# Queries and keys projected from two float32r parts, values projected first

**Profile.** One profiled execution on the slowest core, in us unless ns is written; L12 is line 12 of the kernel. 1 busy time (PEld: TensorE's weight loads), 2 busy tenths in 40 slices (PEclk: granted clock), 3 DMA queues, 4 the chain that ended last, 5 costly groups with the idle time before them and its releaser, 6 DMA issues. The chain is left out here.

```text
span 3175.5 us, 86868 instructions
## 1 busy us (share of the span) xinstructions
PE 2838.8 (89%) x27710; PEld 2091.0 (66%) x27710; DVE 2232.8 (70%) x6033; ACT 1998.1 (63%) x3650; POOL 1530.4 (48%) x1770
## 2 busy tenths in 40 slices
PE   8779999999999999999999999999999977883683
PEld 8746666668666666776666668766666766782462
DVE  7747777768577776877777758777777668886410
ACT  6437777756577776657777756677776658880230
POOL 0245555426355552455555515455553237782586
PEclk9859999989899999999999979999999899995796
DMA  9433333302233332023333311333332001223243
GB/s 339 163 70 86 85 85 85 87 9 40 59 88 82 89 83 65 5 49 86 85 85 85 87 32 17 69 88 85 86 85 72 2 3 32 55 63 41 49 70 32
DMA packets 210774, 228.47 MB, mean 72 GB/s; under 512 B 53928, under 2 KB 196094, under 8 KB 210558
## 3 DMA queue, kind: packets, MB, share of 16 engines
q1 hardware_dynamic: 198968, 216.92, 27.9%
q0 software_dynamic: 11264, 8.66, 2.1%
q10 hardware_dynamic: 326, 0.15, 0.0%
HBM read 50.70 MB, written 17.51 MB: 21 GB/s over the span
## 5 line engine op out<-in xcount | busy, mean ns | idle before, releaser
L1035 DVE TENSOR_REDUCE negmax<-ps 99x4 f32<-99x792 f32 x1024 | 1005.5, 982 | 262.7 <-PE ps L738 257.1
L579 ACT ACTIVATE probs<-ps 99x792 f32<-99x792 f32 x1024 | 847.9, 828 | 338.0 <-PE ps L725 309.6
L725 PE MATMUL ps<-Q,K 49*99 49x198 f32 x4096 | 451.6, 300 | 64.8 <-ACT probs L579 60.2
L782 PE MATMUL ps<-probs,V 99*32 99x198 f32 (+1 forms) x8192 | 472.3, 350 | 0.0
L725 PEld LDWEIGHTS ps<-Q,K 49*99 49x99 f32 x4096 | 265.2, 166 | 231.3 <-ACT probs L579 106.0
L738 PE MATMUL ps<-K,Q 48*99 48x198 f32 x4096 | 377.8, 263 | 10.9 <-DVE negmax L1035 7.8
L478 POOL CAST hi<-xqk 128x396 fp32r<-128x396 f32 x256 | 132.9, 519 | 510.6 <-ACT xqk L558 501.1
L738 PEld LDWEIGHTS ps<-K,Q 48*99 48x99 f32 x4096 | 272.0, 167 | 25.6 <-DVE negmax L1035 14.7
L782 PEld LDWEIGHTS ps<-probs,V 99*32 99x32 f32 (+1 forms) x8192 | 220.8, 112 | 101.4 <-issue 5.1
L480 POOL TENSOR_TENSOR lo<-xqk,hi 128x396 fp32r<-128x396 f32 x256 | 268.0, 1047 | 20.5
L906 PEld LDWEIGHTS ps<-wfc,hid 128*99 128x99 f32 x2048 | 237.4, 167 | 33.5 <-issue 17.7
(11 more groups left out here) (243 smaller groups left out, 5514.8 us busy)
## 6 DMA issues: line engine op xcount, KB each, us to landing
Q<-hi SPq DMA_DIRECT2D x512, 99.0 KB, 3.3
K<-hi SPq DMA_DIRECT2D x512, 99.0 KB, 3.5
xt<-in_x SPq DMA_DIRECT2D x16, 2352.0 KB, 9.8
Q<-lo SPq DMA_DIRECT2D x256, 99.0 KB, 3.5
K<-lo SPq DMA_DIRECT2D x256, 99.0 KB, 3.5
out_dram<-h SPq DMA_DIRECT2D x64, 98.0 KB
table<-r_g SPq DMA_DIRECT2D x64, 98.0 KB
Q<-mT SPq DMA_DIRECT2D x256, 6.2 KB
```

The costliest lines, as they stand in the source:

```text
L579: act.activation(probs[:, 2 * g:2 * g + 2, :], ps[0:R, 0:2, 0:2 * W], ACT.Exp, scale=SCALE).then_inc(probs_ready, 1)
L725: last = pe.matmul(ps[0:R, o, t * W:(t + 1) * W], K[rows, b, c, im * W + t * R:im * W + (t + 1) * R], Q[rows, b, c, im * W:(im + 1) * W], ...
L782: last = pe.matmul(ps[32 * i:32 * i + 32, 4, c * W:(c + 1) * W], V[0:rows_k, b, im * 2 + tk, hd, :], probs[0:rows_k, im * HEADS + hd, tk * ...
L1035: dve.tensor_reduce(negmax[:, im, :, :, c].rearrange("p t o -> p o t"), ps[0:R, 2:4, 0:2 * W].rearrange("p o (t c) -> p o t c", t=2), AX.X ...
```

**Old kernel.**

| | before |
|---|---|
| median of 3 runs | 3168.5 us (3164.99 to 3178.24) |
| the profiled execution | 3177.3 us |
| its span | 3175.5 us |
| PE busy (matmuls) | 2838.8 us, 89% |
| DVE busy | 2232.8 us, 70% |
| ACT busy | 1998.1 us, 63% |
| POOL busy | 1530.4 us, 48% |
| PE busy in 400 to 500 us (attention) | 97.16 us of 100.00 |
| DVE, ACT, POOL busy there | 76.02, 72.15, 52.57 us |

**Computes.**

```python
for i in range(DEPTH):                                   # 4
    y = layernorm(h, ln1_w[i], ln1_b[i])
    qkv = (y @ qkv_w[i] + qkv_b[i]).reshape(B, NTOK, 3, HEADS, hd)
    q, k, v = (qkv[0], qkv[1], qkv[2])                   # after a transpose; 8 heads of 16
    attn = jax.nn.softmax(jnp.einsum('bhnd,bhmd->bhnm', q, k) * scale, axis=-1)
    o = jnp.einsum('bhnm,bhmd->bhnd', attn, v)
    h = h + (o @ proj_w[i] + proj_b[i])
    y = jax.nn.gelu(layernorm(h, ln2_w[i], ln2_b[i]) @ fc1_w[i] + fc1_b[i])
    h = h + (y @ fc2_w[i] + fc2_b[i])
```

**Modification.** The two weights for queries and keys and the turned y are each split into a float32r part and the rest, and each projection becomes three float32r matmuls in place of one float32 matmul. ScalarE copies the turned y twice, as float32 for the values and rounded to float32r; VectorE subtracts the rounded one from PSUM. Values are projected first, then queries, then keys, and the key projection is read out at the start of the next slot. GpSimd writes the centred y in place.

```diff
 # GpSimd, a slot
+if "kload" in on and "tail" in on:
+    parts(n + 2, 1, k_loaded)
 if "norm" in on:
-    norm(n + 4, k + 4)
+    deviation(n + 4)
+    centre(n + 4, k + 4)       # now waits for the turned y of pair n + 3, writes y
+if "norm" in on:
+    scale(n + 4, k + 4)        # y in place
 if "project" in on:
-    both_parts(n + 3)
+    parts(n + 3, 0, q_loaded)
 # ScalarE
 def normed(n):
     act.wait_ge(yT_ps, n + 1)
     wait(act, v_ps, n)
+    wait(act, y_parts, n)
     act.activation(yT[:, :], ps[:, 5, 0:W2], ACT.Copy).then_inc(yT_ready, 1)
+    wait(act, qk_ps, n * 2)
+    act.activation(y_hi[:, :], ps[:, 5, 0:W2], ACT.Copy).then_inc(y_hi_ready, 1)
 # ScalarE, a slot
 exps(n, 0, on)
+if "kload" in on and "tail" in on:
+    projected(n + 2, 1)
...
 exps(n, 3, on)
+exps(n, 4, on)
 if "project" in on:
-    projected(n + 3, 0)
-exps(n, 4, on)
+    values(n + 3, b3)
...
 exps(n, 6, on)
 if "project" in on:
-    projected(n + 3, 1)
+    projected(n + 3, 0)
 exps(n, 7, on)
-if "project" in on:
-    values(n + 3, b3)
 # TensorE
 def project(n, i):
     if i == 0:
-        pe.wait_ge(yT_ready, n + 1)
+        pe.wait_ge(v_ready, n + 1)
     else:
         pe.wait_ge(x_ready, n * 2 + 1)
-    pe.matmul(ps[:, 5, 0:W2], wqkv[:, i * D:(i + 1) * D], yT[:, :], start=True, stop=True).then_inc(qk_ps, 1)
+    cut = slice(i * D, (i + 1) * D)
+    pe.matmul(ps[:, 5, 0:W2], w_hi[:, cut], y_hi[:, :], start=True, stop=False)
+    pe.matmul(ps[:, 5, 0:W2], w_hi[:, cut], y_lo[:, :], start=False, stop=False)
+    pe.matmul(ps[:, 5, 0:W2], w_lo[:, cut], y_hi[:, :], start=False, stop=True).then_inc(qk_ps, 1)
 def project_v(n):
-    pe.wait_ge(x_ready, n * 2 + 2)
+    pe.wait_ge(yT_ready, n + 1)
+    pe.wait_ge(y_parts, n + 1)
 # TensorE, a slot
 group(3)
 if "project" in on:
-    project(n + 3, 0)
+    project_v(n + 3)
...
 group(5)
 if "project" in on:
-    project(n + 3, 1)
+    project(n + 3, 0)
...
 group(7)
 if "project" in on:
-    project_v(n + 3)
+    project(n + 3, 1)
 # VectorE
+def y_low(n):
+    wait(dve, qk_ps, n * 2)
+    dve.wait_ge(y_hi_ready, n + 1)
+    dve.tensor_tensor(y_lo[:, :], ps[:, 5, 0:W2], y_hi[:, :].bitcast(f32), ALU.subtract).then_inc(y_parts, 1)
 # VectorE, a slot
 if "maxima" in on:
     row_max(n + 1, 3)
+if "project" in on:
+    y_low(n + 3)
 if "tail" in on:
     residual(n - 1, k - 1, 0)
 # VectorE, MLP step p
 mlp_residual(p)
 if p + 2 < PAIRS:
     mlp_bias(p + 2)
+if more and p in TURNS:
+    y_low(n1 + TURNS[p])
 # TensorE, MLP step p
 if p - 1 in TURNS:
-    project(n1 + TURNS[p - 1], 0)
+    project_v(n1 + TURNS[p - 1])
...
 if p - 2 in TURNS:
-    project_v(n1 + TURNS[p - 2])
+    project(n1 + TURNS[p - 2], 0)
...
-if p - 1 in TURNS:
-    project(n1 + TURNS[p - 1], 1)
+if p - 2 in TURNS:
+    project(n1 + TURNS[p - 2], 1)
```

More of the change, by code:

```diff
@@ L244, in build @@
             row = sb("brow", [1, D])
-            wqkv = sb("wqkv", [128, 3 * D])
+            wv = sb("wv", [128, D])
             wproj = sb("wproj", [128, D])
@@ L262, in build @@
             rstd = sb("rstd", [R, 4])
-            xc = sb("xc", [R, 4, D])
             y = sb("y", [R, 4, D])
             yT = sb("yT", [128, W2])
+            y_hi = sb("y_hi", [128, W2], f32r)
+            y_lo = sb("y_lo", [128, W2], f32r)
+            w_hi = sb("wqk_hi", [128, 2 * D], f32r)
+            w_lo = sb("wqk_lo", [128, 2 * D], f32r)
             xqk = sb("xqk", [128, 2, W2])
@@ L296, in build @@
             yT_ps, yT_ready = sem("yT_ps"), sem("yT_ready")
+            y_hi_ready, y_parts, w_hi_ready = sem("y_hi_ready"), sem("y_parts"), sem("wqk_hi_ready")
             qk_ps, x_ready, hi_ready, parts_ready = (sem(n) for n in ("qk_ps", "x_ready", "hi_ready", "parts_ready"))
@@ L462, in centre @@
                 def centre(n, j):
+                    wait(pool, yT_ps, n)
                     pool.wait_ge(ln_rstd, n + 1)
                     pool.sem_inc(passed, 1)
-                    pool.tensor_tensor(xc[:, :, :], h[:, bass.ds(j * 4, 4), :], mv[:, :, 0:1].to_broadcast([R, 4, D]), ALU.subtract).then_inc(ln_centred, 1)
+                    pool.tensor_tensor(y[:, :, :], h[:, bass.ds(j * 4, 4), :], mv[:, :, 0:1].to_broadcast([R, 4, D]), ALU.subtract).then_inc(ln_centred, 1)
                 def scale(n, j):
                     hp = h[:, bass.ds(j * 4, 4), :]
-                    wait(pool, yT_ps, n)
                     pool.wait_ge(ln_centred, n + 1)
-                    pool.tensor_tensor(y[:, :, :], xc[:, :, :], rstd[:, :].rearrange("p (t a) -> p t a", a=1).to_broadcast([R, 4, D]), ALU.mult).then_inc(y_ready, 1)
+                    pool.tensor_tensor(y[:, :, :], y[:, :, :], rstd[:, :].rearrange("p (t a) -> p t a", a=1).to_broadcast([R, 4, D]), ALU.mult).then_inc(y_ready, 1)
                     pool.tensor_tensor(hp, hp, bproj[:, :].rearrange("p (a d) -> p a d", a=1).to_broadcast([R, 4, D]), ALU.add).then_inc(hbias, 1)
@@ L526, in layer @@
                                 scale(n1 + NORMS[p - 1], NORMS[p - 1])
-                            if p - 2 in TURNS:
-                                both_parts(n1 + TURNS[p - 2])
+                            if p - 3 in TURNS:
+                                both_parts(n1 + TURNS[p - 3])
                 pool.wait_ge(weights_ready, 1)
@@ L671, in layer @@
                             transposed(p + 2)
-                        if more and p - 1 in TURNS:
-                            projected(n1 + TURNS[p - 1], 0)
+                        if more and p - 2 in TURNS:
+                            projected(n1 + TURNS[p - 2], 0)
                         if p + 1 < PAIRS:
@@ L677, in layer @@
                             normed(n1 + TURNS[p])
-                        if more and p - 2 in TURNS:
-                            values(n1 + TURNS[p - 2], TURNS[p - 2])
+                        if more and p - 1 in TURNS:
+                            values(n1 + TURNS[p - 1], TURNS[p - 1])
                         if p + 4 < PAIRS:
                             normed2(p + 4)
-                        if more and p - 1 in TURNS:
-                            projected(n1 + TURNS[p - 1], 1)
+                        if more and p - 2 in TURNS:
+                            projected(n1 + TURNS[p - 2], 1)
                         if more and p == 29:
@@ L691, in _ @@
                     normed(j)
+                    values(j, j)
                     projected(j, 0)
                     projected(j, 1)
-                    values(j, j)
                 maxima(0, 0)
@@ L750, in turn_y @@
                     pe.wait_ge(y_ready, n + 1)
-                    wait(pe, v_ready, n)
+                    wait(pe, x_ready, n * 2)
                     for t in range(4):
@@ L757, in project @@
                     if i == 0:
-                        pe.wait_ge(yT_ready, n + 1)
+                        pe.wait_ge(v_ready, n + 1)
                     else:
                         pe.wait_ge(x_ready, n * 2 + 1)
-                    pe.matmul(ps[:, 5, 0:W2], wqkv[:, i * D:(i + 1) * D], yT[:, :], start=True, stop=True).then_inc(qk_ps, 1)
+                    cut = slice(i * D, (i + 1) * D)
+                    pe.matmul(ps[:, 5, 0:W2], w_hi[:, cut], y_hi[:, :], start=True, stop=False)
+                    pe.matmul(ps[:, 5, 0:W2], w_hi[:, cut], y_lo[:, :], start=False, stop=False)
+                    pe.matmul(ps[:, 5, 0:W2], w_lo[:, cut], y_hi[:, :], start=False, stop=True).then_inc(qk_ps, 1)
                 def project_v(n):
-                    pe.wait_ge(x_ready, n * 2 + 2)
+                    pe.wait_ge(yT_ready, n + 1)
+                    pe.wait_ge(y_parts, n + 1)
                     for t in range(4):
-                        last = pe.matmul(ps[0:R, 5, t * D:(t + 1) * D], yT[:, t * R:(t + 1) * R], wqkv[:, 2 * D:3 * D], start=True, stop=True)
+                        last = pe.matmul(ps[0:R, 5, t * D:(t + 1) * D], yT[:, t * R:(t + 1) * R], wv[:, :], start=True, stop=True)
                     last.then_inc(v_ps, 1)
@@ L874, in transposes @@
                         if p == 0:
-                            pe.wait_ge(v_ready, n0 + PAIRS)
+                            pe.wait_ge(x_ready, (n0 + PAIRS) * 2)
                         else:
@@ L878, in transposes @@
                         if p == 28 and more:
-                            pe.wait_ge(v_ready, n0 + (PAIRS + 3))
+                            pe.wait_ge(x_ready, n0 * 2 + (PAIRS * 2 + 6))
                         for t in range(4):
@@ L964, in projections @@
                     turn_y(j)
+                    project_v(j)
                     project(j, 0)
                     project(j, 1)
-                    project_v(j)
                 projections(0)
@@ L999, in scale_weights @@
                     dve.wait_ge(rows_ready, l + 1)
-                    dve.tensor_scalar(wqkv[:, 0:2 * D], wqk_raw[:, :], cols[:, 0:1], None, ALU.mult)
-                    dve.tensor_scalar(wqkv[:, 2 * D:3 * D], wqkv_raw[:, 2 * D:3 * D], cols[:, 0:1], None, ALU.mult)
```

(8 more changed lines are left out.)

**Predicted.** TensorE was taken as the bound in the attention loop. Per slot 1.85 - 0.28 + 0.2 = 1.77 us, 205 us over 116 slots, plus 12 us in the MLP stage, on 3168.5 us: about 3385 us, range 3310 to 3430.

**After the run.** The edit cost 11.8% of the run time.

The changed kernel takes 3538.5 us (median of 4 runs, 3531.0 to 3547.6), against 3166.7 us for the kernel before in the same runs: 1.1176 times as long, 95% interval 1.1137 to 1.1216. The forecast was 3385 us with a range to 3430 us: the direction was right, and the time lies 154 us above it.

A forecast was written before the change was run, and what follows sets the result against it.

The forecast's parts named there:

- The stall: Attention slot: TensorE's value projection waits for the subtraction behind row maximum 3, a new stall of about 1.85 us per slot.
- nothing later absorbs the stall: Attention slot: nothing later can pass the wait, so the about 1.85 us lies on the path in each slot.
- 1.77 us: Growth of each projecting attention slot: 1.85 - 0.28 + 0.2 us, giving 205 us over 116 slots.
- the sum: Whole kernel: 3168.5 us plus 217 us for attention slots and MLP stage, about 3385 us.
- The gain of float32r: Query and key projections on TensorE: about 0.63 us in place of 0.77, giving back 0.14 us each, 0.28 per slot.
- the new order there: After group 7 in an attention slot: the short projection hides less of exponential 7, put at 0.2 us.
- The MLP term: MLP stage: the same wait behind a residual and a bias addition, about 1.3 us in 9 turns, 12 us.
- The strongest other way: VectorE subtracts before TensorE needs it; only shorter matmuls count: 36 us off, 3133 us; chance of faster 0.04.

**Why the prediction had the direction and missed the size.**

The main cause is the place of one VectorE instruction. The value projection on TensorE waits for the subtraction that forms y_lo, and the subtraction stood behind row maximum 3, which needs scores that TensorE computes just before. TensorE stands still for 1.80 us in every attention slot, and after it its clock is low in nearly every second slot. With only that subtraction moved ahead of the row maximum, and all other parts of the change kept, the kernel took 3210.6 us in place of 3538.5 us, while the kernel before takes 3168.8 us. With it moved the clock stands at 1.00 in the slots, and the four attention stages take 1879.7 us in place of 2219.8 us (1876.8 us before the change).

- **The stall was forecast rightly.** The forecast added up the row maximum and a subtraction of 0.57 us to a stall of 1.85 us; the trace has 0.56 us and 1.80 us. (The size of the subtraction does not follow from the row it was scaled from: 0.425 us for 256 elements, scaled by length, would be 0.66 us for 396. In the trace of the kernel before a like addition of 512 elements takes 0.689 us, and a straight line through the two gives 0.57 us.) It said that nothing later absorbs the stall. With nothing but a wait of 1.23 us added to the kernel before, each slot grew by 1.30 us and the kernel took 3322.1 us, 153 us more. The slot at full clock grew by 1.91 us, from 14.39 to 16.30, where 1.77 us had been forecast; over 116 slots that is 16 us too little.
- **The step that failed: the sum ran at an unchanged clock.** The forecast priced the stall as idle time only, and took all matmuls around it at the durations of the kernel before. But after the stall TensorE runs for a few microseconds at 1.2 in place of 2.4 GHz in nearly every second slot. Such a slot takes 17.80 us in place of 16.30 us, with the same instructions in it. In sum the four attention stages grew by 343 us, of which 222 us are stall and order, and 121 us go with the clock: 78 us in 51 slots like that one, and the rest at the starts and ends of the stages. Those 121 us are most of the 154 us by which the forecast was short; the slot adds 16 us and the MLP stages 14 us. It is the stall and not the new kind of matmul: with the stall kept and the projections back in float32 the kernel took 3533.1 us, with a low stretch in 44 slots, and with the stall gone and float32r kept the clock stood at 1.00 in the slots.
- What the Trainium skill says under "TensorE: Matmul & The Clock Gate", section "What's actually happening", points the same way: the full clock has to be earned by activity, and the clock is either full or half. The traces agree. In the kernel before the granted clock is 1.00 from 400 to 500 us, where TensorE is busy for 97.16 of 100 us; in the changed kernel the same eight matmuls take 2.00 us in place of 1.09 us right after a stall.
- **The gain of float32r was sized too high.** The forecast had 0.14 us for each projection, 0.28 us in a slot, from a float32 projection that holds TensorE 0.77 us and three float32r matmuls at 0.18 us each plus a start. Without the stall, kernels with and without float32r differ by 0.13 us in a slot (14.45 and 14.58 us). One projection went from 0.77 to 0.65 us; the other stands after group 7, where the next scores start 0.88 us later with either kind of matmul. The forecast had put 0.2 us on the new order there, and that was well sized: with the stall gone and float32 kept, a slot takes 0.19 us more than before the change.
- The Trainium skill, "FP8 and Floating Point Precision", section "TensorE Precision Notes", has float32 as four passes through the array, so by an estimate from that page three passes in place of four would save a quarter of the array's time at best. The trace is in line with that and gives less: 0.65 against 0.77 us is 16%.
- **The MLP term was sized too low.** The forecast had a wait of 1.3 us in 9 turns, 12 us. The stages grew by 26 us. The wait for the subtraction was 1.61 us in six of the turns and about 2.0 us in the other three, 15.7 us in all, and a second wait had been overlooked: the next y is turned only after ScalarE has copied the keys, which are now projected last (0.34, 0.57 and 0.68 us in the three turns of a stage, 4.8 us in all). In the last turn of each stage the value projection behind the wait also takes some 1.9 to 2.0 us in place of 1.09, as in the attention slots; that part of the remaining 5 us was not added up.
- **The strongest other way was possible in the attention stages and would not have helped enough.** The forecast had named VectorE subtracting before TensorE needs it, at 3133 us. With the subtraction early there the stall does vanish, but the kernel still takes 3210.6 us: the MLP stages are 29 us longer than before the change, and a slot is 0.06 us longer and not 0.28 us shorter, since float32r gains 0.13 us and the order costs 0.19 us. The change stays a small loss. By an estimate, with the 29 us gone too it would still be at some 3180 us and no gain; that was not run.

**What to carry to other kernels.**

When a change makes the busiest engine wait for a second one, look at what stands ahead of the awaited instruction in the second engine's order: here a 0.56 us subtraction behind a 0.97 us reduction was worth 328 us, and one line moved up took it back. Price a repeated stall of TensorE twice, once as idle time and once as the matmuls after it at half the clock; where the kernel before runs at a clock of 1.00 with hardly any idle time, its durations need not be those of a kernel with gaps. Whether the second price is due has to be read from a trace: here a stall of 1.80 us in each slot brought it, and one of 1.23 us hardly did. A wait on an engine that is 97% busy was passed on in full (1.23 us of wait, 1.30 us of slot), though VectorE had a quarter of its time free.

**What the hardware showed that was not expected.**

- A stall of 1.80 us in each slot of 16.3 us was followed by a low clock in 51 of 112 slots, one of 1.23 us in each slot of 15.7 us in 8 of 112, and without a stall in none, the starts of the stages left aside. With half a microsecond more of standing still the low stretches multiplied, though the two kernels also differ in the order of their projections. In these two the cost did not grow in step with the length: 153 us for the shorter stall, 328 us for the longer.
- Three float32r matmuls of 396 columns between float32 work held TensorE 0.65 us, while in a row of their own kind they follow one another in 0.18 us: the first, at 559.38, was followed only at 559.67.
- The granted clock moves the time of one and the same kernel: the runs of the kernel before spread from 3151.2 to 3182.8 us, the fastest with a mean clock of 0.938 and the slowest with 0.925. Within one run, its third attention stage took 473.8 us at a clock of 0.95 and its fourth 458.4 us at 0.99.
